# The attention's wide row selection moved from VectorE to ScalarE, in two steps and two halves a group

**Profiler page.** One profiled execution on the slowest core, in us unless ns is written; L12 is line 12 of the kernel. 1 busy time (PEld: TensorE's weight loads), 2 busy tenths in 40 slices (PEclk: granted clock), 3 DMA queues, 4 the chain that ended last, 5 costly groups with the idle time before them and its releaser, 6 DMA issues. The chain is left out here.

```text
span 4339.6 us, 63449 instructions
## 1 busy us (share of the span) xinstructions
PE 3191.9 (74%) x10630; PEld 1859.9 (43%) x10631; DVE 2932.3 (68%) x7863; ACT 1220.1 (28%) x3590; POOL 2716.1 (63%) x2875
## 2 busy tenths in 40 slices
PE   3099997777777777657777777775687777777777
PEld 2074443444444444334444444442454444434443
DVE  9676663666666666668888888888735555555555
ACT  0223332222222222245555555553430000000000
POOL 0440313777777777677777777772037777777776
PEclk9999998878778887766766666776887777777777
DMA  2323443333333333344444444441033333333333
GB/s 76 102 74 145 167 159 131 110 112 111 111 111 110 111 112 111 101 131 130 134 135 134 129 135 135 129 134 45 5 103 110 111 111 110 111 111 111 109 112 99
DMA packets 202111, 491.26 MB, mean 113 GB/s; under 512 B 53598, under 2 KB 93650, under 8 KB 201898
## 3 DMA queue, kind: packets, MB, share of 16 engines
q0 software_dynamic: 133616, 366.39, 29.9%
q1 hardware_dynamic: 68282, 122.91, 8.1%
HBM read 408.30 MB, written 86.13 MB: 114 GB/s over the span
## 5 line engine op out<-in xcount | busy, mean ns | idle before, releaser
L1703 DVE TENSOR_TENSOR b_sums<-b_sums,a_ps 128x256 f32 x1764 | 742.0, 421 | 514.8 <-PE a_ps L1710 490.1
L1669 POOL DMA_INDIRECT a_G<-m_t,a_r_idx x882 | 838.9, 951 | 329.0 <-issue 245.3
L1669 POOL DMA_INDIRECT Hh<-rel_t,a_r_idx x882 | 839.6, 952 | 324.9 <-issue 233.2
L1285 POOL DMA_INDIRECT Hh<-z_t,at_r_idx x882 | 858.4, 973 | 270.3 <-issue 229.2
L1710 PE MATMUL a_ps<-a_G,a_S 128*128 128x256 f32 x1764 | 743.3, 538 | 270.4 <-DVE a_S L1695 127.0
L1710 PE MATMUL a_ps<-Hh,a_S 128*128 128x256 f32 x1764 | 699.5, 497 | 301.8 <-issue 129.3
L1583 PE MATMUL at_ps<-Hh,at_S 128*128 128x260 f32 x1764 | 793.7, 571 | 168.7 <-DVE b_sums L1413 117.3
L1710 PEld LDWEIGHTS a_ps<-a_G,a_S 128*128 128x128 f32 x1764 | 381.3, 253 | 608.2 <-DVE a_S L1695 245.3
L1710 PEld LDWEIGHTS a_ps<-Hh,a_S 128*128 128x128 f32 x1764 | 341.0, 230 | 610.9 <-issue 268.3
L1583 PEld LDWEIGHTS at_ps<-Hh,at_S 128*128 128x128 f32 x1764 | 372.0, 261 | 342.2 <-issue 143.3
L1413 DVE TENSOR_TENSOR b_sums<-b_sums,at_ps 128x260 f32 x882 | 373.0, 423 | 118.0 <-DVE b_sums L1413 52.8
(11 more groups left out here) (366 smaller groups left out, 3570.7 us busy)
## 6 DMA issues: line engine op xcount, KB each, us to landing
rel_t<-t_o SPq DMA_DIRECT2D x98, 512.0 KB, 2.6
at_drow<-item_ldst_d SPq DMA_DIRECT2D x49, 576.0 KB
Hh<-rel_t,a_r_idx POOLq DMA_INDIRECT x882, 2.8
Hh<-z_t,at_r_idx POOLq DMA_INDIRECT x882
a_G<-m_t,a_r_idx POOLq DMA_INDIRECT x882, 2.8
z_t<-a_o SPq DMA_DIRECT2D x49, 132.0 KB, 1.9
h_d<-Hh SPq DMA_DIRECT2D x5, 1280.0 KB, 5.3
m_t<-m_o SPq DMA_DIRECT2D x50, 128.0 KB, 1.7
```

The lines of the kernel that those rows point to most:

```text
L1285: pool.indirect_dma_start(out=G[:, b, k, :], out_offset=None, in_=env["z_t"][:, :], in_offset=bass.IndirectOffsetOnAxis(ap=r_idx[:, b, k:k ...
L1669: pool.indirect_dma_start(out=self.G[:, k, :], out_offset=None, in_=self.table[:, :], in_offset=bass.IndirectOffsetOnAxis(ap=self.r_idx[:, ...
L1703: v.tensor_tensor(to, to, self.ps[k % NS][:, :], ALU.add).then_inc(self.added, 1)
```

**Old kernel.**

| what | before |
|---|---|
| median of the timed runs | 4336.85 us |
| profiled execution, its time | 4341.35 us |
| its span | 4339.6 us |
| busy in the span: PE, PEld, DVE | 3191.9, 1859.9, 2932.3 us |
| busy in the span: ACT, POOL | 1220.1, 2716.1 us |
| from 2200 to 2400 us, in the attention: DVE, POOL | 163.24, 152.46 us |
| the same stretch: PE, ACT | 156.23, 105.42 us |
| granted PE clock in it | 0.69 |

**Task.**

```python
z = jnp.einsum('nd,hdf->nhf', h, W)
es = jnp.einsum('nhf,hf->nh', z, a_src)
ed = jnp.einsum('nhf,hf->nh', z, a_dst)
e = jax.nn.leaky_relu(es[src] + ed[dst], SLOPE)
e = jnp.where(e == 0.0, NEG, e)
m = jax.ops.segment_max(e, dst, num_segments=N)
m = jnp.where(jnp.isfinite(m), m, 0.0)
ex = jnp.exp(e - m[dst])
denom = jax.ops.segment_sum(ex, dst, num_segments=N)
safe = jnp.where(denom[dst] > 0.0, denom[dst], 1.0)
alpha = ex / safe
out = jax.ops.segment_sum(alpha[:, :, None] * z[src], dst, num_segments=N)
```

**Modification.** Two new functions take over what `select` did on VectorE. `first_rows` keeps there only the narrow comparison of one column, `oh`. `look_rows` makes `sel` on ScalarE, in halves of 1152 columns: the absolute distance of a row's destination and the partition's number, written to a bf16 buffer, and then Relu of 1 minus it. The halves for group g+2 come after the items 11 and 13 of group g; those of the groups 0 and 1 are made ahead of the loop. TensorE now waits for each half by itself.

```diff
+                pool.iota(npidx[:, :], pattern=[[0, 1]], base=0, channel_multiplier=-1,
...
+                def look_rows(g, b, n, q):
+
+                    act.wait_ge(rl[b], 16 * (H + 1) * (n + 1))
+                    wait(act, looked, g)
+                    act.sem_inc(off, 1)
+                    wait(act, selected, 2 * g + q)
+                    r = slice(q * U * P // 2, (q + 1) * U * P // 2)
+                    act.activation(gap[:, :], drow[:, b, r], ACT.Abs, bias=npidx[:, 0:1]).then_inc(off, 1)
+                    act.wait_ge(off, 4 * g + 2 * q + 2)
+                    act.activation(sel[:, r], gap[:, :], ACT.Relu, bias=env["one_c"][:, 0:1], scale=-1.0)\
+                        .then_inc(selected, 1)
...
                         select(i + k, k, b)
+                        if k in (K_LOCAL + 1, K_CARRY + 1) and more(g, 2):
+                            look_rows(g + 2, b, n + 1, (k - K_LOCAL - 1) // 2)
...
                 columns(0, 0)
+                for q in range(2):
+                    look_rows(0, 0, 0, q)
                 scores_in(0)
                 totals_in(0)
+                for q in range(2):
+                    look_rows(1, 1, 0, q)
                 exponentials(0, 0)
...
-                def select(g, b, n):
+                def first_rows(g, b, n):
 
                     v.wait_ge(rl[b], 16 * (H + 1) * (n + 1))
-                    wait(v, looked, g)
-                    v.tensor_scalar(sel[:, :], drow[:, b, :], pidx[:, 0:1], None, ALU.is_equal).then_inc(selected, 1)
                     v.tensor_scalar(oh[:, b:b + 1], drow[:, b, 0:1], pidx[:, 0:1], None, ALU.is_equal)\
-                        .then_inc(selected, 1)
+                        .then_inc(firsts, 1)
...
-                        if k == 0:
-                            pe.wait_ge(selected, 2 * g + 2)
+                        if k in (0, U // 2):
+                            pe.wait_ge(selected, 2 * g + 1 + k // (U // 2))
```

More of the change, by code:

```diff
@@ L1265, in attention @@
             "shifted", "exps", "exps_turned", "factors_out", "distances", "selections", "scaled", "products", "added"))
-        split, parts = ph.sem("split"), ph.sem("ed_parts")
+        split, parts, firsts, off = ph.sem("split"), ph.sem("ed_parts"), ph.sem("first_rows"), ph.sem("offsets")
+        npidx, gap = ph.sb("npidx", [P, 1]), ph.sb("gap", [P, U * P // 2], BF16)
         gs = [ph.sem(f"gathered{i}") for i in range(2)]
@@ L1269, in attention @@
         CN = 13
-        CONST = 11
+        CONST = 12
         with nc.Block() as block:
@@ L1274, in _ @@
                 pool.iota(pidx[:, :], pattern=[[0, 1]], base=0, channel_multiplier=1,
+                          allow_small_or_imprecise_dtypes=True).then_inc(const, 1)
+                pool.iota(npidx[:, :], pattern=[[0, 1]], base=0, channel_multiplier=-1,
                           allow_small_or_imprecise_dtypes=True).then_inc(const, 1)
@@ L1474, in rebase @@
                     c = Chain(v, link, CN * g + C_REBASE)
-                    v.wait_ge(selected, 2 * g + 2)
+                    v.wait_ge(firsts, g + 1)
                     c(v.tensor_scalar(noh[:, :], oh[:, b:b + 1], -1.0, 1.0, ALU.mult, ALU.add))
@@ L1500, in step @@
                         if k == K_SELECT and more(g, 2):
-                            select(g + 2, b, n + 1)
+                            first_rows(g + 2, b, n + 1)
                         if k == K_LOCAL and more(g, 1):
@@ L1508, in _ @@
                 ed_parts()
-                select(0, 0, 0)
+                first_rows(0, 0, 0)
                 v.memset(sums[:, :, :], 0.0).then_inc(parts, 1)
@@ L1515, in _ @@
                 maxima(0, 0)
-                select(1, 1, 0)
+                first_rows(1, 1, 0)
                 groups(v, step)
```

**Predicted.** Two nearly equal bounds of about 23 us a group: GpSimd's gathers and, slightly slower, the cross-engine chain for the next group. Both halves fit, the chain gains 49 x 0 = 0 us, hence 4336 us, range 4314 to 4360 us.

**Effect.** The edit hardly moved the run time (-0.27%).

| | before | after |
|---|---|---|
| median of 9 timed runs each | 4336.45 us | 4324.46 us |
| ratio to before, 95% interval | 1 | 0.9973 (0.9962 to 0.9983) |
| profiled execution: its time, its span | 4341.35 us, 4339.6 us | 4324.63 us, 4322.8 us |

A forecast was written before the change was run, and what follows sets the result against it.

The forecast's parts named there:

- the likeliest case: Whole kernel: time stays within 0.2% of before, chance 0.40, against 0.31 faster and 0.29 slower by over 0.2%.
- time freed on VectorE: Attention, between scores and first scans: 0.81 us a group off VectorE, 40 us in 49 groups, none expected on the chain.
- time lost on ScalarE: Attention: four added ScalarE passes a group, 2.3 us a half, both fitting, so nothing on the chain.
- little of the 0.81 us would shorten the chain: Attention, after the scores: totals come from TensorE, busy there without a gap, so little of VectorE's 0.81 us is gained.
- the first half of the selection just fits into the 2.26 us: ScalarE ahead of the totals: two passes of 1.14 us, 2.3 us a half, just fit its 2.26 us of idleness.
- the second half delays the exponentials by 1.0 us: ScalarE ahead of the exponentials: 2.3 us against 1.25 us idle; some 1.0 us later, within 1.9 us before TensorE's transposition.
- the gathers run without a gap: GpSimd in the attention: gathers fill 23.0 us a group, so only part of VectorE's 40 us can be gained.

**Why the prediction was right in its range and wrong in its reason.**

**The time.** It was forecast to stay most likely within 0.2% of 4336 us, in a range of 4314 to 4360 us. The kernel took 4324.46 us, a ratio of 0.9973 (0.9962 to 0.9983). The range held it, the likeliest case did not: the change is a small gain. That it is so small is partly luck: two terms that were both put at nothing, time freed on VectorE and time lost on ScalarE, went opposite ways (0.42 and 0.26 us a group at the carries, below).

**The main cause.** VectorE works in order, and its pass of 0.81 us stood between the scores and everything that follows them: the first scans, the scaling of item 12, an add, the carries. Without it the first scans start 0.55 us earlier (3.88 to 3.33 us after the scores, medians of 44 groups), the carries 0.16 us (6.53 to 6.37) and the transposed exponentials, for which the next group's scaling waits, 0.30 us (12.47 to 12.17). A group takes 22.78 instead of 23.04 us, 12.5 us in 48. With the pass put back at its place on VectorE, beside ScalarE's, the kernel took 1.0005 of the time before (0.9995 to 1.0015). With the same pass in VectorE's idle time ahead of the scores it took 0.9981 (0.9971 to 0.9991). So the place in VectorE's queue decides whether there is a gain, and is the main cause of it.

Not all of the 0.30 us has this source. 0.13 us of it lies between the carries and the shifted scores (3.42 us before, 3.29 us after), where VectorE has the same operations in both kernels. Two small ones there, the second copy of the carries and the subtraction behind it, took 0.42 and 0.32 us in 42 of 44 groups before, and in 16 after; in most of the others they took about 0.2 and 0.15 us. Each time the slow copy had begun 0.55 to 0.61 us after the start of a gather on GpSimd. So it seems that before the change a gather also held up the chain in nearly every group. With the pass put back in either place this happened in 22 and 23 of 44 groups, so it doesn't explain the difference between those two runs; how much of the 12 us it makes stays open, since no run moved the gathers alone.

**That little of the 0.81 us would shorten the chain, because TensorE, from which the totals come, works through its products without a gap.** This step failed. TensorE did pass most of it on: it began the totals 0.49 us earlier (5.10 to 4.61 us after the scores). And the step left out a second way: the carries also wait for VectorE itself. Before, VectorE came to the carries from its own add, at 6.53 us, after ScalarE had the totals; with no wide selection on either engine it came there at 6.11 us. So 0.42 us of the 0.81 us lay on the chain at that point.

**That the first half of the selection just fits into the 2.26 us that ScalarE idled ahead of the totals.** This term was mis-sized. Four passes at 1.14 us, scaled from a copy of 1024 columns, were an estimate; they take 1.24 and 1.255 us:

```profile
L1343 ACT ACTIVATE at_gap<-at_drow,at_npidx x98: 1237/1240/1255, 1841.0 to 2941.0; 128x1152 bf16<-128x1152 bf16 x98
L1345 ACT ACTIVATE at_sel<-at_gap,one_c x98: 1254/1255/1257, 1842.3 to 2942.3; 128x1152 bf16<-128x1152 bf16 x98
```

These lines of the two operations' view after the change give the shortest, median and longest in ns. A half is 2.5 us and not 2.3, and without VectorE's pass the totals are also there earlier: with no wide selection on either engine ScalarE fetched them at 5.52 us, after the change at 5.82 us. So ScalarE fetches them late, and VectorE, which before had waited for these copies once (1.4 us in all), waits for them in 48 groups, 14.6 us in all. In the run without any selection the carries come at 6.11 instead of 6.37 us: 0.26 us of the 0.42 us went back here. The Trainium skill's page "ScalarE: Activation LUTs", section "What ACT_TABLE_LOAD costs", gives about 280 ns plus 0.833 ns a column for an activation whose bias is a pointer to a column; for 1152 columns that is an estimate of 1.24 us, and the trace agrees (1.240 and 1.255 us).

**That the second half delays the exponentials by 1.0 us, for which TensorE has 1.9 us of room.** This held. They end at 11.70 instead of 10.58 us after the scores (medians), 1.1 us later, and yet TensorE turns them back as long after VectorE's shifted scores as before: 12.47 - 9.95 = 2.52 us, and 12.17 - 9.66 = 2.51 us. Without any selection it is 11.91 - 9.39 = 2.52 us. The room shrank, though: the exponentials end 0.47 us ahead of the transposition (12.17 - 11.70), before it was 1.89 us (12.47 - 10.58). TensorE's wait for its product just ahead of the transposition is 7.3 us in 17 cases from 2200 to 2600 us in both kernels; after the change it is put down to ScalarE's exponential of the factors.

**That the gathers run without a gap and allow only a part of VectorE's time to be gained.** Half right. There was no gap: no pause between two gathers was longer than 0.31 us. But their row of 23.0 us a group was no limit of theirs: freed of the wide pass they took 22.5 to 22.7 us a group in the groups 0 to 32, and began to hold the scores only in the run without any selection, at some 22.7 us. They did get 21.8 us shorter in sum, but that wasn't the gain: stretched to about the same length (960 and 962 ns a gather) by VectorE's pass at either place, between the scores and the scans or ahead of the scores, they went with 1.0005 and 0.9981 of the time before.

**What to carry to other kernels.**

Ask of an operation that is to be moved where it stands in its engine's own order, and which operation of the chain comes next on that same engine; its length counts only as far as that one waits for nothing else. Then look at the new engine's idle time on both sides of what it owes to the chain: a pass that fills a wait to the brim makes this engine the last to arrive, since the wait gets shorter when the rest gets faster. Two causes of equal size are told apart by keeping the work and moving it into an idle stretch.

**What the runs showed of the hardware that was not expected.**

A wide bf16 pass of VectorE and a gather issued by GpSimd stretch one another, and which of the two is stretched depends on when they meet. In the kernel before, 756 of 882 gathers took 0.94 to 0.96 us. One took 1.31 us when the pass, which kept its 0.81 us, began 0.38 us after it (at 2420.78):

```profile
2417.89 0.95 POOL L1285 DMA_INDIRECT Hh<-z_t,at_r_idx  x1 [0.30 <-issue]
...
2420.40 1.31 POOL L1285 DMA_INDIRECT Hh<-z_t,at_r_idx  x1 [0.30 <-issue]
```

In the group before, pass and gather began together (2397.69 us), and neither was longer than usual (0.81 and 0.94 us). With the pass ahead of the scores it took 0.82 us in one group and 1.02 us in the next, where it began 0.51 us after a gather that kept its 0.95 us:

```profile
2407.82 0.95 POOL L1289 DMA_INDIRECT Hh<-z_t,at_r_idx  x1 [0.30 <-issue]
...
2408.33 1.02 DVE L1412 TENSOR_SCALAR at_extra<-at_drow,at_pidx 128x2304 bf16<-128x2304 bf16 x1
```

The Trainium skill's page "SBUF — State Buffer", section "SBUF: two separate sides", tells of a port pair that VectorE and GpSimd share, an exclusive lock that goes, for some kinds of VectorE's operations and for GpSimd's, to whichever starts first, for the whole instruction. The trace agrees that one of the two gives way, but not that it is always the later one: the gather of 1.31 us had begun 0.38 us ahead of the pass. Which of VectorE's operations take the lock was not tried here.

Before the change the gathers' lead over the scores (from the start of a group's last gather to its scores) stayed at 5.0 to 5.2 us from group 8 on until the last group, at the chain's pace and with no pause over 0.31 us. After it the lead grew to 7.9 to 8.4 us by group 32, where the gathers wait for a buffer. It seems that collisions with VectorE, the wide pass above all, held them in step; this is only argued from the two traces, and no run was made for it.
